# Score maxima of a graph attention: eight heads as pairs of keys, none alone, and the masks made in pieces

## The chip, the cores and the metric

The kernel runs on one core of a Trainium2 chip. The metric is the device time of one execution in microseconds (us). Three runs of the kernel before took 2290.33, 2293.35 and 2294.26 us; the median is 2293.35. A further, profiled execution took 2294.91 us.

## The reference

Four graph layers over 3125 nodes of 128 features and 100000 edges `(src, dst)`, each followed by a residual and a layer norm. The change is in the second, a multi-head attention over each node's neighbours:

```python
Q = relu(x @ query_kernel + query_bias)[row]      # row = source of an edge, and the node itself
K = relu(x @ key_kernel + key_bias)[col]          # col = its destination, and the node itself
att = jnp.sum(Qh * Kh, axis=-1)                   # 8 heads of 16 features
smax = segment_max(att, row)                      # the part that the change rewrites
sexp = exp(att - smax[row]); alpha = sexp / segment_sum(sexp, row)[row]
out = segment_sum(Vh * alpha, row) + bias
x = layernorm(x + out)
```

## The kernel before

The graph is held dense: `m.at[q, b, k]` counts the edges from query `q` of row block `b` (25 blocks of 128 queries, `SB`) to key `k`. The stages run one after another, with a barrier between them: counting the edges, the first layer (which also makes queries, keys and values), the score maxima, the attention proper, and two graph convolutions (the chain stage at the end).

`score_maxima` gives, for each query and head, the largest score over its neighbours. A score is a matmul of the queries (each fp32 number cut into bf16 pieces, `KS` = 96 rows) by the keys. Keys that are no neighbours must lose: a mask `far = relu(limit - limit*count)` (ScalarE, L1419) is large where the count is zero and is subtracted. Most heads are *paired*: keys `lo` and `hi` lie opposite each other, and `max(lo - far_a, hi - far_b) = (hi - far_b) + relu((lo - hi) - (far_a - far_b))`. So TensorE multiplies by the stored key gap `lo - hi` (L1386) and adds `-(far_a - far_b)` by a matmul with minus the identity (L1391), into one PSUM half, the low one; it puts `hi` (L1397) and `-far_b` (L1401) into the other, the high one. ScalarE rectifies the low half (L1431); VectorE adds the high half and takes the maximum in one operation (L1469), with a read of its accumulator behind it. GpSimd makes `far_a - far_b` in place, once a part (L1444).

The 1568 key pairs are done in two *parts*, of 768 and 800 pairs (`PARTS`); a part number `r` is row block `r // 2`, part `r % 2`, 50 in all. A *unit* is one head of one part. PSUM holds two units: unit `n` uses `lows[n % 2]` and `highs[n % 2]`. For unit `n` TensorE waits until unit `n - 2` is rectified before the low half, and until its maximum is taken before the high half; ScalarE's result has two buffers too (`rise`).

Two heads, 6 and 7, are *lone*: TensorE computes `lo` and `hi` without masks, two groups in place of four; ScalarE has nothing to do for them, and VectorE subtracts the mask and takes the maximum itself, once for each half (L1474, L1479), with `far_a` and `far_b`. They are done for part `r + 1` after the paired heads 1 and 3 of part `r` (`ALONE_AFTER`, the list `order`), so that GpSimd can overwrite `far_a` before the paired heads of `r + 1`. The masks of part `r + 1` are made whole: those of `far_a` (one operation for a 768 part, three for an 800 part, `key_pieces`) behind the rectification of head 0, those of `far_b` behind that of head 1. Once a block VectorE gathers the partial maxima (L1458), and in three blocks it also sums a row of the graph for the degrees (L1485).

The queries of a block are loaded ahead, the keys once, at the start, head by head in the order of `load_keys` (L1332 for gaps, L1326 for the others); TensorE waits by group of heads (`key_group`). The gaps are made and stored by the first layer for the paired heads alone (`PR = PAIRED * HD` partitions, L850).

The functions that the diff touches follow, with the lines of the profile.

Of the kernel before, what the change touches and what calls it, by code (L numbers as in the profile page):

```python
# [18 lines left out]
P = 128  # L19
# [733 lines left out]
PAIRED = 6  # L753
FINITE = 1.0e30
ALONE_AFTER = (1, 3)
# [498 lines left out]
def score_maxima(nc, m, qs, ks, kd, mall):  # L1254
# [7 lines left out]
    with ExitStack() as c2:  # L1262
# [9 lines left out]
        mx = [tail[:, P + 64 * i:P + 64 * i + 64].bitcast(F32).rearrange("p (h k) -> p h k", h=HH) for i in range(2)]  # L1272
        q = [sb2(f"q{i}", [KS, HH, P], BF16) for i in range(2)]
        far_b = [sb2(f"far_b{i}", [P, PW], BF16) for i in range(2)]
        far_a = [sb2(f"far_a{i}", [P, PW], BF16) for i in range(2)]
# [3 lines left out]
        half_scored, scored, risen, half_maxed, maxed = (sem(n) for n in "half_scored scored risen half_maxed maxed".split())  # L1279
        far_a_made, far_b_made, far_gap_made, ready = (sem(n) for n in "far_a_made far_b_made far_gap_made ready".split())  # L1280
# [8 lines left out]
        alone = list(range(PAIRED, HH))  # L1289
        order = [(0, h) for h in alone]  # L1290
        for r in range(NR):
            for h in range(PAIRED):
                order.append((r, h))
                if h in ALONE_AFTER and r + 1 < NR:
                    order.append((r + 1, alone[ALONE_AFTER.index(h)]))
        NALL = len(order)
        pairs_to, last_of = [0], {}
        for n, (r, h) in enumerate(order):
            pairs_to.append(pairs_to[-1] + (h < PAIRED))
            last_of[r] = n  # L1300
        alones_to = [n - pairs_to[n] for n in range(NALL + 1)]
        lone_at = {r: n for n, (r, h) in enumerate(order) if h >= PAIRED}
        pair_at = [n for n in range(NALL) if order[n][1] < PAIRED]

        def rise(k, w):
            return rise_a[:, 0:w] if k % 2 == 0 else pads[:, 0:w // 32, :]

        def shaped(k, a):
            return a if k % 2 == 0 else a.rearrange("p (b n) -> p b n", n=32)
# [11 lines left out]
        def load_half(eng, h, z, part, loaded):  # L1321

            for c0, c1 in key_pieces(part):
                w, at = PAIR_W[c0], FIRST[c0] * P
                src = ks[0:KS, h, at:at + 2 * w * (c1 - c0)].rearrange("r (c z n) -> r c z n", z=2, n=w)[:, :, z]
                eng.dma_start(kk[h][:, z, PAIR_AT[c0]:PAIR_AT[c1]].rearrange("r (c n) -> r c n", n=w), src).then_inc(loaded, 16)  # L1326

        def load_keys(eng, part, h):
            lo, hi = PARTS[part]
            loaded = keys_loaded[key_group(part, h)]  # L1330
            if h < PAIRED:
                eng.dma_start(kk[h][:, 0, lo:hi], kd[0:KS, h, lo:hi]).then_inc(loaded, 16)  # L1332
            else:
                load_half(eng, h, 0, part, loaded)
            load_half(eng, h, 1, part, loaded)

        def key_loads(group):
            n = 0
            for part in range(NPT):
                for h in range(HH):  # L1340
                    if key_group(part, h) == group:
                        k = len(key_pieces(part))
                        n += k + (1 if h < PAIRED else k)
            return n

        @block.sync
        def _(sp):
            def load(b, slot):
                if b >= 2:
                    sp.wait_ge(scored, last_of[NPT * (b - 2) + NPT - 1] + 1)  # L1350
# [10 lines left out]
            for h in range(PAIRED):  # L1361
                load_keys(sp, 1, h)
# [4 lines left out]
        def _(pe):  # L1367
# [4 lines left out]
            for n, (r, h) in enumerate(order):  # L1372
                b = r // NPT
                lo, w = width(r)
                pair = h < PAIRED
                if r % NPT == 0 and h in (0, PAIRED):
# [3 lines left out]
                if n >= 2:  # L1380
                    if order[n - 2][1] < PAIRED:
                        pe.wait_ge(risen, pairs_to[n - 1])
                    else:
                        pe.wait_ge(half_maxed, alones_to[n - 1])
                for c, k in columns(w):
                    last = nc.tensor.matmul(lows[n % 2][:, c:c + k], q[b % 2][:, h, :], kk[h][:, 0, lo + c:lo + c + k],  # L1386
                                            start=True, stop=not pair)
                if pair:
                    pe.wait_ge(far_gap_made, r + 1)
                    for c, k in columns(w):  # L1390
                        last = nc.tensor.matmul(lows[n % 2][:, c:c + k], minus, far_a[r % 2][:, c:c + k],  # L1391
                                                start=False, stop=True)
# [467 lines left out]
```

## Time and profile before

| | |
|---|---|
| median of 3 runs | 2293.35 us |
| profiled execution | 2294.91 us |
| its span, first to last instruction | 2293.2 us |
| TensorE (PE) matmuls busy | 1988.8 us, 87% |
| VectorE (DVE) busy | 1824.2 us, 80% |
| ScalarE (ACT) busy | 1396.5 us, 61% |
| GpSimd (POOL) busy | 539.7 us, 24% |
| mean granted TensorE clock | 0.957 of full |

Busy is the time in which an engine had an instruction at work. PEld is TensorE's loading of weights, beside its matmuls; SPq and ACTq are DMAs issued from SyncE's and ScalarE's queues. Matmuls overlap in the pipe, so the pace of TensorE is read from the starts of its groups, not from their durations. Names are the program's: `ps` is PSUM, `counts` holds several buffers, among them four heads' keys and one of the two `rise` buffers.

### The profile page before, as it was taken

The page shows a single profiled execution, that of the slowest core. Times are in us where ns is not written, and L with a number is a line of the kernel's source. Part 1 is how long each engine was busy: PE and PEld are TensorE (multiplying, and loading weights), DVE is VectorE, ACT ScalarE, POOL GpSimd, SP SyncE. Part 2 cuts the span into 40 slices and gives each one's busy share as a digit, 9 for nine tenths or more (in the row PEclk, how much of TensorE's full clock was granted, in tenths as well). Part 3 has the DMA queues.
Part 4 walks back from the last instruction along what each step waited for, and adds up shares of the span by engine and source line. Part 5 has one row for each costly group of instructions (what it writes and reads, how often), then busy time and mean ns, then how long its engine had stood idle before and what let it go on. Part 6 is the DMA issues. An engine that isn't in the chain of part 4 may idle for free. (4 is left out here: it accounts for less than half of the span.)

```text
span 2293.2 us, 39801 instructions
## 1 busy us (share of the span) xinstructions
PE 1988.8 (87%) x12771; PEld 921.8 (40%) x12772; DVE 1824.2 (80%) x2668; ACT 1396.5 (61%) x2005; POOL 539.7 (24%) x488
## 2 busy tenths in 40 slices
PE   5888888998498898999989898989898887799998
PEld 3556554666244444444432222222222222354545
DVE  7999994997388888888879999999999998442222
ACT  4998884666265665666659787878787786100000
POOL 3544542111011111111120176029302020310000
PEclk9999999999699999999999999999999999899999
DMA  0000002566500000000024444444444442100000
GB/s 22 0 0 0 0 0 84 183 230 234 130 11 8 11 8 8 11 11 8 11 57 124 113 123 108 122 115 119 115 118 115 117 111 71 38 1 1 1 10 20
DMA packets 278335, 147.14 MB, mean 64 GB/s; under 512 B 175231, under 2 KB 273941, under 8 KB 278190
## 3 DMA queue, kind: packets, MB, share of 16 engines
q1 hardware_dynamic: 275908, 144.06, 22.5%
q8 instruction: 85, 1.39, 0.3%
q10 hardware_dynamic: 2282, 1.20, 0.2%
q14 instruction: 60, 0.49, 0.1%
HBM read 103.40 MB, written 41.78 MB: 63 GB/s over the span
## 5 line engine op out<-in xcount | busy, mean ns | idle before, releaser
L1727 DVE SCALAR_TENSOR_TENSOR counts<-counts,att_a 128x1792 f32<-128x1792 f32 x263 | 530.0, 2063 | 23.8 <-ACT counts L1698 23.8
L1698 ACT ACTIVATE counts<-ps 128x896 f32<-128x896 f32 x526 | 454.4, 915 | 106.0 <-PE ps L1625 104.7
L1625 PE MATMUL ps<-att_q,att_k 99*128 99x448 bf16 x1400 | 335.9, 363 | 28.5 <-issue 24.2
L1634 PE MATMUL ps<-counts,att_v 128*32 128x448 f32 x2104 | 258.0, 563 | 39.7 <-DVE counts L1727 10.9
L499 ACT ACTIVATE counts<-ps 128x899 f32 x261 | 246.8, 946 | 43.4 <-PE ps L446 32.7
L1625 PEld LDWEIGHTS ps<-att_q,att_k 99*128 99x128 bf16 x1400 | 109.9, 99 | 356.1 <-issue 167.0
L619 PE MATMUL ps<-counts 128*128 128x512 bf16 (+1 forms) x1050 | 206.8, 358 | 18.4 <-DVE counts L687 18.4
L442 PE MATMUL ps<-hot 128*128 128x192 bf16 (+1 forms) x523 | 161.8, 327 | 56.4 <-ACT hot L502 47.3
L1444 POOL TENSOR_TENSOR max_far_a<-max_far_a,max_far_b 128x768 bf16<-128x768 bf16 (+1 forms) x50 | 83.6, 1671 | 527.3 <-DVE counts L1474 527.3
L1431 ACT ACTIVATE max_rise<-ps 128x768 f32<-128x768 f32 (+1 forms) x150 | 123.3, 822 | 132.4 <-PE ps L1391 131.6
L1469 DVE CUSTOM_DVE_ANT_1 counts<-ps,counts 128x768 f32<-128x768 f32 (+1 forms) x150 | 146.2, 975 | 72.4 <-ACT counts L1431 47.2
L417 POOL TENSOR_TENSOR counts<-counts,hot 128x29 bf16 x261 | 158.1, 606 | 188.3 <-ACT hot L502 179.0
L638 ACT ACTIVATE ch_aggt<-ps 128x512 f32<-128x512 f32 (+1 forms) x21 | 11.6, 552 | 299.2 <-PE ps L619 299.2
L1727 DVE SCALAR_TENSOR_TENSOR att_e<-att_e,att_a 128x1792 f32<-128x1792 f32 x87 | 182.5, 2098 | 5.0 <-ACT att_e L1698 5.0
L1431 ACT ACTIVATE counts<-ps 128x768 f32<-128x768 f32 (+1 forms) x150 | 122.9, 819 | 102.2 <-PE ps L1391 57.1
L1698 ACT ACTIVATE att_e<-ps 128x896 f32<-128x896 f32 x174 | 150.1, 915 | 31.9 <-PE ps L1625 31.6
L1469 DVE CUSTOM_DVE_ANT_0 max_rise<-ps,max_rise 128x768 f32<-128x768 f32 (+1 forms) x150 | 145.7, 972 | 27.7 <-ACT max_rise L1431 21.8
L1607 POOL TENSOR_TENSOR counts<-counts 112x512 f32<-112x512 f32 x7 | 145.2, 20746 | 72.2 <-DMA counts<-state 72.2
L1391 PE MATMUL ps<-max_far_a,counts 128*128 128x512 bf16 x600 | 152.2, 335 | 2.3 <-POOL max_far_a L1444 2.3
L1401 PE MATMUL ps<-max_far_b,counts 128*128 128x512 bf16 x600 | 151.1, 333 | 0.0
L619 PEld LDWEIGHTS ps<-counts 128*128 128x128 bf16 x1050 | 103.1, 98 | 117.6 <-POOL counts L646 18.8
L444 PE MATMUL ps<-hot 128*128 128x108 bf16 (+1 forms) x523 | 130.6, 260 | 0.0
(240 smaller groups left out, 3419.8 us busy)
## 6 DMA issues: line engine op xcount, KB each, us to landing
att_k<-keys SPq DMA_DIRECT2D x175, 198.0 KB
att_v<-values SPq DMA_DIRECT2D x175, 128.0 KB
counts_turned<-counts SPq DMA_DIRECT2D x25, 784.0 KB, 4.9
att_a<-counts_turned SPq DMA_DIRECT2D x175, 112.0 KB
max_q<-queries SPq DMA_DIRECT2D x25, 192.0 KB, 3.0
att_q<-queries SPq DMA_DIRECT2D x24, 173.2 KB
queries<-fl_cuts SPq DMA_DIRECT2D x24, 128.0 KB
keys<-fl_cuts SPq DMA_DIRECT2D x24, 128.0 KB
```

Of the source, the lines that this page charges most:

```text
L417: pool.tensor_tensor(column, column, shared[k % NSH], op=ALU.add).then_inc(added, 1)
L442: nc.tensor.matmul(win[:, 0:SA, ds(at, n)], row(h, u, 0), cols[:, 0:SA, :], start=z == 0, stop=z == G - 1)
L499: nc.scalar.activation(m.counts[:, :, ds(base[k % LOADED] + 1, WG - 1)], group_window(k % 4)[:, :, 1:WG], ACT.Copy).then_inc(evac, 1)
L619: last = nc.tensor.matmul(bank_agg[i % 2][:, 0:n], pieces[k % 2][:, q, b, :], m.at[:, b, at:at + n], start=b + q == 0, stop=q == 2 and b = ...
L1391: last = nc.tensor.matmul(lows[n % 2][:, c:c + k], minus, far_a[r % 2][:, c:c + k], start=False, stop=True)
L1401: last = nc.tensor.matmul(highs[n % 2][:, c:c + k], minus, far_b[r % 2][:, c:c + k], start=False, stop=True)
L1431: nc.scalar.activation(rise(k, w), shaped(k, lows[n % 2][:, 0:w]), ACT.Relu).then_inc(risen, 1)
L1469: v.tensor_tensor_reduce(out=rise(k, w), in0=shaped(k, high), in1=rise(k, w), scale=1.0, scalar=0.0, op0=ALU.add, op1=ALU.max, accum_out=t ...
L1625: last = nc.tensor.matmul(m.bank[2 * (n % NS) + z][:, 0:CW], k[i][:, 2 * h + z, :], q[:, 2 * h + z, :], start=True, stop=True)
L1634: last = nc.tensor.matmul(m.bank[2 * NS + d % 2][VW * z:VW * (z + 1), 0:CW], vv[d // 2 % DG][:, head, :], quad[(2 * SB * c + d) % NQ][:, z ...
L1698: nc.scalar.activation(e[n % NE][:, :, :], m.ps[:, 2 * (n % NS):2 * (n % NS) + 2, 0:CW], ACT.Exp).then_inc(exped, 1)
L1727: v.scalar_tensor_tensor(w, w, FINITE, a[i % DG][:, :].unsqueeze(1).to_broadcast([P, 4, CW]), op0=ALU.min, op1=ALU.mult).then_inc(weighed, 1)
```

## The change

All eight heads become paired (`PAIRED = 8`); the lone units, their order list, their two VectorE operations and the memsets of their partial maxima go. Units run in plain order, part by part, head by head. `far_a` is renamed `far_gap`. The masks of part `r + 1` are made in pieces (`mask_pieces`): four for a 768 part, behind the rectifications of heads 0 to 3 of the part before, six for an 800 part, behind those of heads 0 to 5. TensorE's wait for GpSimd's difference stands at head 0 alone. The key groups that TensorE waits for at the start are now head 0, heads 1 to 3 and 4 to 7 for the first part, and heads 0 to 3 and 4 to 7 for the second. The first layer makes and stores the gaps of all heads.

```diff
-PAIRED = 6
+PAIRED = 8
-ALONE_AFTER = (1, 3)
...
+        def mask_pieces(part):
+            return (((0, 2), (2, 3)), ((3, 4), (4, 6), (6, 7)))[part]
+
         def key_group(part, h):
-            return (3 if h < 3 or h >= PAIRED else 4) if part else 0 if h >= PAIRED else 1 if h < 2 else 2
+            return (3 if h < 4 else 4) if part else 0 if h == 0 else 1 if h < 4 else 2
...
             load(0, 0)
-            for h in alone:
-                load_keys(sp, 0, h)
-            for h in range(PAIRED):
+            for h in range(HH):
                 load_keys(sp, 0, h)
             load(1, 1)
-            for h in alone:
-                load_keys(sp, 1, h)
-            for h in range(PAIRED):
+            for h in range(HH):
                 load_keys(sp, 1, h)
...
                 if n >= 2:
-                    if order[n - 2][1] < PAIRED:
-                        pe.wait_ge(risen, pairs_to[n - 1])
-                    else:
-                        pe.wait_ge(half_maxed, alones_to[n - 1])
+                    pe.wait_ge(risen, n - 1)
...
-            make(0, 0, far_a[0], far_a_made)
-            make(0, 1, far_b[0], far_b_made)
-            for n, (r, h) in enumerate(order):
+            for z in range(2):
+                for c0, c1 in mask_pieces(0):
+                    mask(0, z, c0, c1)
+            for n in range(NALL):
+                r, h = n // HH, n % HH
                 lo, w = width(r)
-                if h < PAIRED:
-                    k = pairs_to[n]
-                    act.wait_ge(half_scored, n + 1)
-                    if k >= 2:
-                        act.wait_ge(maxed, pair_at[k - 2] + 1)
-                    nc.scalar.activation(rise(k, w), shaped(k, lows[n % 2][:, 0:w]), ACT.Relu).then_inc(risen, 1)
-                    if h == 0 and r + 1 < NR:
-                        make(r + 1, 0, far_a[(r + 1) % 2], far_a_made)
-                    if h == 1 and r + 1 < NR:
-                        make(r + 1, 1, far_b[(r + 1) % 2], far_b_made)
+                act.wait_ge(half_scored, n + 1)
+                if n >= 2:
+                    act.wait_ge(maxed, n - 1)
+                nc.scalar.activation(rise(n, w), shaped(n, lows[n % 2][:, 0:w]), ACT.Relu).then_inc(risen, 1)
+                if r + 1 < NR:
+                    pieces = mask_pieces((r + 1) % NPT)
+                    if h == 0 and r:
+                        act.wait_ge(scored, HH * r)
+                        act.wait_ge(far_gap_made, r)
+                    if h < 2 * len(pieces):
+                        mask(r + 1, h // len(pieces), *pieces[h % len(pieces)])
```

On ScalarE, in a 768 part, from the rectification of head 0 on (`ps` to `max_rise` or `counts` is a rectification, `counts` to `max_far` a mask of the next part), before:

```order
L1431 ACTIVATE max_rise<-ps 128x768
L1419 ACTIVATE max_far_a<-counts,out_norm 128x256
L1419 ACTIVATE max_far_a<-counts,out_norm 128x384
L1419 ACTIVATE max_far_a<-counts,out_norm 128x160
L1431 ACTIVATE counts<-ps 128x24x32
L1419 ACTIVATE max_far_b<-counts,out_norm 128x256
L1419 ACTIVATE max_far_b<-counts,out_norm 128x384
L1419 ACTIVATE max_far_b<-counts,out_norm 128x160
L1431 ACTIVATE max_rise<-ps 128x768
```

The same place after the change:

```order
L1393 ACTIVATE max_rise<-ps 128x768
L1380 ACTIVATE max_far_gap<-counts,out_norm 128x256
L1393 ACTIVATE counts<-ps 128x24x32
L1380 ACTIVATE max_far_gap<-counts,out_norm 128x384
L1393 ACTIVATE max_rise<-ps 128x768
L1380 ACTIVATE max_far_gap<-counts,out_norm 128x160
L1393 ACTIVATE counts<-ps 128x24x32
L1380 ACTIVATE max_far_b<-counts,out_norm 128x256
L1393 ACTIVATE max_rise<-ps 128x768
```

Three masks in a row have become one behind each rectification, and the last of the six stands behind that of head 5.

On TensorE, in an 800 part, around a lone unit before (L1386 and L1397 are the keys, L1391 and L1401 the masks; a group is two matmuls):

```order
L1391 MATMUL ps<-max_far_a,counts 128x288
L1397 MATMUL ps<-counts,max_q 128x512
L1397 MATMUL ps<-counts,max_q 128x288
L1401 MATMUL ps<-max_far_b,counts 128x512
L1401 MATMUL ps<-max_far_b,counts 128x288
L1386 MATMUL ps<-max_keys,max_q 128x512
L1386 MATMUL ps<-max_keys,max_q 128x256
L1397 MATMUL ps<-max_keys,max_q 128x512
L1397 MATMUL ps<-max_keys,max_q 128x256
L1386 MATMUL ps<-counts,max_q 128x512
L1386 MATMUL ps<-counts,max_q 128x288
L1391 MATMUL ps<-max_far_a,counts 128x512
```

After the change every unit looks like this one:

```order
L1353 MATMUL ps<-max_keys,max_q 128x512
L1353 MATMUL ps<-max_keys,max_q 128x288
L1358 MATMUL ps<-max_far_gap,counts 128x512
L1358 MATMUL ps<-max_far_gap,counts 128x288
L1364 MATMUL ps<-max_keys,max_q 128x512
L1364 MATMUL ps<-max_keys,max_q 128x288
L1367 MATMUL ps<-max_far_b,counts 128x512
L1367 MATMUL ps<-max_far_b,counts 128x288
```

The lone unit of the next part (two groups, 768 wide) no longer stands between the paired ones, and its head comes with four groups in its own part.

## Rows read from the trace of the kernel before

**Rows 1.** Busy time by window, in us; columns as in the first row.

```profile
core 0: us, PE busy (x) PEld busy (x) DVE busy (x) ACT busy (x) POOL busy (x), PEclk, DMA share, GB/s
...
599.00:1183.00 584.00, 525.19 (x2790) 248.99 (x2790) 478.12 (x1019) 357.79 (x498) 81.94 (x49) 0.97 0.06 13
...
920.00:1120.00 200.00, 184.89 (x1004) 87.41 (x1003) 169.03 (x369) 127.79 (x178) 30.09 (x18) 1.00 0.04 10
...
1960.00:2293.00 333.00, 322.77 (x1725) 172.61 (x1725) 111.28 (x287) 18.00 (x34) 35.29 (x65) 0.99 0.02 7
```

**Rows 2.** Groups, 620 to 1180 us: count | busy, mean ns | idle before.

```profile
L1469 DVE CUSTOM_DVE_ANT_1 counts<-ps,counts 128x768 f32<-128x768 f32 (+1 forms) x147 | 143.3, 975 | 69.2 <-ACT counts L1431 46.8 <-PE ps L1401 22.4
...
L1479 DVE CUSTOM_DVE_ANT_0 ps<-ps,max_far_b 128x768 f32<-128x768 f32 (+1 forms) x96 | 97.5, 1015 | 0.0
```

**Rows 3.** Waits, 600 to 1183 us: who waited for whom, us, times, longest.

```profile
PEld ps L1386 <- DVE counts L1474: 58.2, 91, 3.9
...
DVE counts L1469 <- ACT counts L1431: 47.2, 56, 1.2
```

**Rows 4.** Timeline, GpSimd, and TensorE behind it: start, us, engine, line.

```profile
1149.53 1.70 POOL L1444 TENSOR_TENSOR max_far_a<-max_far_a,max_far_b 128x800 bf16<-128x800 bf16 x1 [9.85 <-DVE counts L1474]
...
1171.93 1.70 POOL L1444 TENSOR_TENSOR max_far_a<-max_far_a,max_far_b 128x800 bf16<-128x800 bf16 x1 [9.85 <-DVE counts L1474]
...
1173.77 0.50 PE L1391 MATMUL ps<-max_far_a,counts 128*128 128x512 bf16 x2
```

**Rows 5.** Timeline of the last paired units, all engines.

```profile
1174.79 0.50 PE L1386 MATMUL ps<-counts,max_q 96*128 96x512 bf16 x2
...
1175.67 0.84 ACT L1431 ACTIVATE counts<-ps 128x800 f32<-128x800 f32 x1 [0.52 <-PE ps L1391]
...
1176.15 0.50 PE L1386 MATMUL ps<-counts,max_q 96*128 96x512 bf16 x2
...
1176.54 0.99 DVE L1469 CUSTOM_DVE_ANT_1 counts<-ps,counts 128x800 f32<-128x800 f32 x1 [0.36 <-ACT counts L1431]
...
1177.45 0.08 DVE L1469 DVE_READ_ACCUMULATOR2_ANT counts<- 128x1 f32 x1
```

**Rows 6.** Groups by shape: ScalarE's masks.

```profile
L1419 ACT ACTIVATE max_far_a<-counts,out_norm 128x768 bf16<-128x768 bf16 x25 | 25.4, 1017 | 16.1 <-PEq L767 16.1
...
L1419 ACT ACTIVATE max_far_a<-counts,out_norm 128x256 bf16<-128x256 bf16 x25 | 14.8, 590 | 0.0
```

**Rows 7.** Timeline, ScalarE, masks of an 800 part behind head 0.

```profile
821.08 0.81 ACT L1431 ACTIVATE max_rise<-ps 128x768 f32<-128x768 f32 x1 [0.73 <-PE ps L1391]
...
821.79 1.60 ACT L1419 ACTIVATE max_far_a<-counts,out_norm 128x256 bf16<-128x256 bf16 x3
...
823.29 0.79 ACT L1431 ACTIVATE counts<-ps 128x768 f32<-128x768 f32 x1
```

**Rows 8.** Timeline around a degree sum.

```profile
797.50 3.41 DVE L1485 TENSOR_REDUCE out_norm<-counts 128x1 f32<-128x3136 bf16 x1
...
801.93 0.82 PE L1386 MATMUL ps<-counts,max_q 96*128 96x512 bf16 x2 [3.56 <-DVE counts L1474]
...
807.70 0.49 PE L1401 MATMUL ps<-max_far_b,counts 128*128 128x512 bf16 x2
```

**Rows 9.** Timeline of the stage's start.

```profile
588.31 2.14 SPq L1326 DMA_DIRECT2D max_keys<-keys  x4
...
593.28 0.80 PE L1386 MATMUL ps<-max_keys,max_q 96*128 96x512 bf16 x2 [18.94 <-DMA max_keys<-keys]
...
596.98 5.92 SPq L1326 DMA_DIRECT2D max_keys<-keys  x12
...
603.41 1.40 SPq L1326 DMA_DIRECT2D counts<-keys  x3
...
610.19 0.85 PE L1386 MATMUL ps<-max_keys,max_q 96*128 96x512 bf16 x2 [6.86 <-DMA counts<-keys]
...
631.39 0.49 PE L1386 MATMUL ps<-counts,max_q 96*128 96x512 bf16 x2
```

**Rows 10.** Timeline, the last gap stores of the first layer.

```profile
581.17 4.47 ACTq L850 DMA_DIRECT2D key_gaps<-fl_qk  x6
```

More of the change, by code:

```diff
@@ L1278, in score_maxima @@
         sem = lambda name: c2.enter_context(nc.semaphore("max_" + name))
[L1279 to L1280 removed]
+        half_scored, scored, risen, maxed, far_a_made, far_b_made, far_gap_made, ready = \
+            (sem(n) for n in "half_scored scored risen maxed far_a_made far_b_made far_gap_made ready".split())
         q_loaded = [sem(f"q_loaded{i}") for i in range(2)]
@@ L1288, in score_maxima, with rise, shaped @@
         NR = NPT * SB
-        alone = list(range(PAIRED, HH))
-        order = [(0, h) for h in alone]
-        for r in range(NR):
-            for h in range(PAIRED):
[L1293 to L1297, printed above, removed]
-        for n, (r, h) in enumerate(order):
[L1299 to L1309, printed above, removed]
+        NALL = NR * HH
+        def rise(n, w):
+            return rise_a[:, 0:w] if n % 2 == 0 else pads[:, 0:w // 32, :]
+        def shaped(n, a):
+            return a if n % 2 == 0 else a.rearrange("p (b n) -> p b n", n=32)
         def width(r):
@@ L1371, in _ @@
             pe.wait_ge(ready, 1)
-            for n, (r, h) in enumerate(order):
+            for n in range(NALL):
+                r, h = n // HH, n % HH
                 b = r // NPT
                 lo, w = width(r)
-                pair = h < PAIRED
-                if r % NPT == 0 and h in (0, PAIRED):
+                if r % NPT == 0 and h == 0:
                     pe.wait_ge(q_loaded[b % 2], 16 * (b // 2 + 1))
@@ L1380, in _ @@
                 if n >= 2:
-                    if order[n - 2][1] < PAIRED:
-                        pe.wait_ge(risen, pairs_to[n - 1])
-                    else:
-                        pe.wait_ge(half_maxed, alones_to[n - 1])
+                    pe.wait_ge(risen, n - 1)
                 for c, k in columns(w):
-                    last = nc.tensor.matmul(lows[n % 2][:, c:c + k], q[b % 2][:, h, :], kk[h][:, 0, lo + c:lo + c + k],
-                                            start=True, stop=not pair)
-                if pair:
+                    nc.tensor.matmul(lows[n % 2][:, c:c + k], q[b % 2][:, h, :], kk[h][:, 0, lo + c:lo + c + k],
+                                     start=True, stop=False)
+                if h == 0:
                     pe.wait_ge(far_gap_made, r + 1)
-                    for c, k in columns(w):
-                        last = nc.tensor.matmul(lows[n % 2][:, c:c + k], minus, far_a[r % 2][:, c:c + k],
-                                                start=False, stop=True)
+                for c, k in columns(w):
+                    last = nc.tensor.matmul(lows[n % 2][:, c:c + k], minus, far_gap[r % 2][:, c:c + k],
+                                            start=False, stop=True)
                 last.then_inc(half_scored, 1)
@@ L1396, in _ @@
                 for c, k in columns(w):
-                    last = nc.tensor.matmul(highs[n % 2][:, c:c + k], q[b % 2][:, h, :], kk[h][:, 1, lo + c:lo + c + k],
-                                            start=True, stop=not pair)
-                if pair:
-                    for c, k in columns(w):
-                        last = nc.tensor.matmul(highs[n % 2][:, c:c + k], minus, far_b[r % 2][:, c:c + k],
-                                                start=False, stop=True)
+                    nc.tensor.matmul(highs[n % 2][:, c:c + k], q[b % 2][:, h, :], kk[h][:, 1, lo + c:lo + c + k],
+                                     start=True, stop=False)
+                for c, k in columns(w):
+                    last = nc.tensor.matmul(highs[n % 2][:, c:c + k], minus, far_b[r % 2][:, c:c + k],
+                                            start=False, stop=True)
                 last.then_inc(scored, 1)
@@ L1406, in _, with mask @@
         def _(act):
[L1407 removed]
+            def mask(r, z, c0, c1):
                 b, (lo, w) = r // NPT, width(r)
[L1410 to L1420 removed]
@@ new lines, in _ @@
+            for n in range(NALL):
+                r, h = n // HH, n % HH
+                lo, w = width(r)
+                act.wait_ge(half_scored, n + 1)
[9 more added lines that the diff above has]
+                        mask(r + 1, h // len(pieces), *pieces[h % len(pieces)])
```

82 lines of the change are left out of this document (24 added, 58 removed).

## The prediction

> **What bounds the kernel now.** The page's first part comes first: TensorE is busy for 87% of the span, but that is an average over stages, so I cut the span at the stage that the change rewrites. The score maxima run from about 587 to 1183 us. In their windows TensorE is busy for 525 of 584 us, VectorE for 478, ScalarE for 358, at a mean granted clock of 0.97, and the DMA is almost idle [rows 1]: three engines, each with holes. The reader is to look for who makes the holes.
>
> The groups say what a unit costs VectorE. A paired head is one operation of 0.97 us. A lone head is two operations of about 1.0 us (the second is shown), each with a read of its result behind it [rows 2]. The waits say where it hurts: TensorE stands 58.2 us at the PSUM that a lone unit's first operation still reads. Elsewhere it is ScalarE's turn: where masks stand in a row, the next rectification is late by their sum, and VectorE waits 47.2 us for it [rows 3]. So no engine is the bound; the order hands the wait round.
>
> The pace: I call two parts, one row block of 128 queries, a block. GpSimd works once a part, and its starts two parts apart give 1171.93 - 1149.53 = 22.40 us for a block [rows 4].
>
> What TensorE needs if nobody stops it is read where nobody does, in the last paired units: from 1174.79 to 1176.15, 1.36 us for four groups of 800 columns, at 2.4 GHz [rows 5]. With 768 columns it is 1.31 us in proportion.
>
> **The change, part by part.**
> Steady pace. All 16 units of a block are paired: 8 x 1.31 + 8 x 1.36 = 21.36 us of TensorE, against 12 paired and 4 lone units before (12 x 1.335 + 4 x 0.67 = 18.7 us, and 3.7 us of holes). The change gives TensorE 2.7 us more to do a block and wins only if the holes go. Do they?
>
> - VectorE: 16 x 0.97 = 15.5 us a block, before 12 x 0.97 + 4 x 2.0 = 19.6 at most. The round trip stands in rows 5: low half starts at 1174.79, rectification at 1175.67, maximum at 1176.54, closing read at 1177.45. That PSUM may be written again 0.14 us after its reader is done (GpSimd ends at 1171.93 + 1.70, TensorE goes on at 1173.77 [rows 4]), at 1177.53 + 0.14 = 1177.67; TensorE comes for it at 1174.79 + 2 x 1.36 + 0.68 = 1178.19. Slack 0.5 us.
> - ScalarE: masks of 768 and 256 columns last 1.02 and 0.59 us [rows 6], a line of 0.84 ns a column and 0.38 us fixed; so 512, 384 and 160 columns last 0.81, 0.70 and 0.51. Back to back they cost less than they last: a rectification starting at 821.08 gives way at 821.79, and three masks of 1.80 us together at 823.29 [rows 7], so 0.71 us, and 0.49, 0.60 and 0.41 us. In the 768 part a rectification with its piece is 1.20, 1.31 or 1.12 us: at most TensorE's unit. In the 800 part it is 0.74 + 0.71 = 1.45 us against 1.36, and the next 0.74 + 0.49 = 1.23: late by 0.09 us and caught up. Both are inside the slack, so I cost the masks at 0. If they cost what they last, the 768 part has 1.40, 1.51, 1.32, twice, and the 800 part 1.65, 1.43, twice: late by at most 0.7 us, 0.2 over the slack, which the next units without a mask take back.
> - GpSimd's difference for the 800 part must be there when TensorE comes to the next part's second group, 8 x 1.31 + 0.34 = 10.82 us after the part began. The last mask piece stands behind the sixth rectification: 5 x 1.31 + 0.88 + 0.71 + 0.51 = 8.65, then 0.14 us to GpSimd, 1.70 us of work, 0.14 us to TensorE = 10.63 us. In time by 0.2 us; I cost it at 0. Late by 0.3 us it would be 0.1 x 24 = 3 us.
> - The gather of a block reads 128x16 in place of 128x32, beside TensorE: 0.
>
> The Trainium skill, "VectorE: DVE Perf Modes", section on the TRN2 errata, says that operations from SBUF pay a fixed cost per instruction, on ScalarE too, and advises tiles of 512 elements or more. That speaks against pieces. Rows 6 agree that there is a fixed part, and by the rule the two more pieces a block would cost 2 x 0.28 x 24 = 13 us if ScalarE set the pace; by the slack above they cost nothing.
>
> Three blocks are different. VectorE's degree sum of 3.41 us stands in them; TensorE stopped for 3.56 us, came back at 1.2 GHz, and was at 2.4 GHz again at 807.70, 5.8 us later [rows 8]. After the change the sum holds up unit 2's maximum: it was due 1.31 + 1.72 = 3.03 us after unit 1 began and now starts at 2.76 + 3.5 = 6.2; TensorE is let on at 7.2 and was ready at 3 x 1.31 + 0.655 = 4.58: it stops for 2.6 us, not 3.6. If the clock falls again, some 5 us at half rate cost 2.4 us more (2.9 us by rows 8): 5 us a time, 15 us in all. If so short a stop leaves the clock up, it is 8 us. The nearest row is the fall at 3.56 us, so 15.
>
> From the third part to the last matmul: 24 x 21.36 + 15 = 527.6 us. Before: the third part's first paired group at 631.39 [rows 9], the last unit's end five units after 1174.79, at 1181.59: 550.2 us. **Gain 22.6 us.**
>
> Start. Now the lone heads go first, and the second part waits until 610.19 for its keys, 6.86 us, because the lone heads' twelve loads (from 596.98, 5.92 us) are issued ahead of heads 0 to 2; after it the clock is low once more [rows 9]. Changed: four loads issued from 588.31 to 590.45 led to a matmul at 593.28, 2.8 us after the last; head 0 needs two, issued by 589.3: TensorE at 592.1, with GpSimd's difference done (masks 2.5 us + 1.8, from 587.6). Unit 0 at 1.2 GHz takes 2.56 us; heads 1 to 3 are issued by 592.3 and there by 595.1. Two more units at 1.2 GHz, about 5 us until the clock rises, then 5 x 1.31: the part ends at 606.8. The second part's loads start at 596.98 as now, about 1.9 us a head (three take 1.40, one 0.5 [rows 9]); heads 0 to 3 are issued by 604.6 and there 1.6 us later, at 606.2 (now: issued by 602.9 + 3 x 1.9 = 608.6, matmul at 610.19), in time. Heads 4 to 7 are there at 613.8, TensorE at 612.3: 1.5 us of wait, then 4 x 1.36: the third part begins at 619.3, not 631.39. **Gain 12.1 us.**
>
> The first layer stores key gaps of 8 heads, not 6: a third more of those bytes, the same number of issues. The last six, of 96 partitions, take 4.47 us on ScalarE's queue ahead of the stage [rows 10]. In proportion they would end 1.5 us later; if the number of issues decides, at the same time. I take 0, bounds -0.5 and +1.5 us. The other six chunks' stores stand in SyncE's queue beside a busy TensorE: 0 likewise, at most 6 x 1.5.
>
> Sum: 34.7 us, made against the profiled execution's 2294.91 us (span 2293.2): 2260.2. The median shown is 1.56 us lower, 2258.7; I add 1.3 us for small stops at the differences: 2260.0.
>
> **Rivals.**
> 1. *ScalarE sets the pace.* If masks and rectifications do not overlap, ScalarE needs 8.46 + 2 x 1.31 and 6.16 + 4 x 1.36 in the two parts, 22.68 us a block, when no later unit makes up for it. For it: ScalarE has little air in six units of eight. Against: the overlap in rows 7, and the units without a mask. Price 24 x 1.32 = 32 us: about 2291. Half of it gives 2276.
> 2. *The clock stays up in the three blocks.* Then 15 becomes 8: 2253. For it: 2.6 us is shorter than the stop in rows 8.
> 3. *Slower: TensorE's clock gives way when it has no holes.* Today holes hide a dip; afterwards each per cent below 2.4 GHz costs 5.1 us. The gain is gone at a mean of 0.935, and the kernel is 0.2% slower from 0.926; at 0.92 it is 2301. For it: 0.97 over the stage now. Against: the full 1.00 from 920 to 1120 us, and the chain stage at the end, which runs TensorE 97% busy at 0.99 [rows 1].
> 4. *The start gains nothing*, as loads or gap stores come later than worked out: 2272.
>
> **How the numbers follow.** Forecast 0.66; rival 1 0.12, a third of it at the full price; rival 2 0.11; rival 3 0.04; rival 4 0.05; others 0.02. The forecast's own range is 2254 to 2266. The 80% range takes in rivals 2 and 4 and nearly the half price of rival 1: 2251 to 2275. A measurement of this kernel tells about 0.2% (4.6 us) from no change. Faster: 0.66 + 0.08 + 0.11 + 0.05 = 0.90; same 0.05, rival 1 at the full price and half of the others; slower 0.05.
>
> **What would show it.** Right: blocks of 21.4 us by GpSimd's starts; TensorE without holes but in three blocks; VectorE idle 0.3 to 0.4 us a unit, waiting for ScalarE or TensorE; no wait for DMA over 2 us at the start. Wrong: TensorE's high half waiting for VectorE in ordinary blocks (rival 1), a granted clock under 1.00 there (rival 3), TensorE waiting for GpSimd at each second part.

## The result, and the profile after

The changed kernel takes 2254.77 us (median of 4 runs, 2252.63 to 2258.32), against 2293.1 us before (median of 4 in the same series): a ratio of 0.9835 with a 95% interval of 0.9821 to 0.9848. It was run again in a later series and gave 2253.84 us, a ratio of 0.9841 (0.9826 to 0.9855). The forecast was 2260.0 with a range of 2251 to 2275.

The page of the changed kernel, its first part:

```profile
span 2252.7 us, 40377 instructions
PE 2001.0 (89%) x13171; PEld 980.8 (44%) x13172; DVE 1747.2 (78%) x2466; ACT 1487.4 (66%) x2155; POOL 473.2 (21%) x488
```

TensorE's share of the span has gone from 87% to 89%, an average over all stages. The windows of the stage in the changed kernel, with the columns of [rows 1]:

```profile
586.00:1146.00 560.00, 542.44 (x3208) 312.57 (x3209) 406.63 (x835) 450.62 (x648) 85.58 (x52) 0.98 0.08 19
586.00:620.00 34.00, 28.47 (x147) 15.27 (x148) 16.72 (x35) 21.31 (x32) 4.97 (x3) 0.83 0.67 159
620.00:920.00 300.00, 293.21 (x1738) 169.06 (x1736) 223.74 (x452) 245.73 (x355) 45.19 (x27) 0.99 0.04 10
920.00:1120.00 200.00, 200.00 (x1201) 116.03 (x1199) 148.15 (x309) 168.30 (x242) 31.75 (x19) 1.00 0.04 10
```

The last row answers to the window 920 to 1120 of [rows 1]: TensorE was busy for 184.89 of 200 us and is now busy for all 200.00, at full clock, while ScalarE went from 127.79 to 168.30 us and VectorE from 169.03 to 148.15. The holes have gone; TensorE alone is now the bound. What is left stands in the other two windows, 620 to 920 (6.8 us, the degree sums) and the start.

The waits say the same. Waits of the changed kernel, 620 to 1140 us: who waited for whom, us, times, longest. This answers to [rows 3].

```profile
POOL max_far_gap L1408 <- ACT max_far_b L1380: 437.9, 47, 15.2
DVE counts L1427 <- ACT counts L1393: 68.7, 185, 0.6
DVE max_rise L1427 <- ACT max_rise L1393: 60.6, 184, 0.7
...
PE ps L1364 <- DVE counts L1427: 6.8, 3, 2.3
```

TensorE waits for VectorE three times in all. Before, the longest in total of its matmuls' own waits, 600 to 1183 us, was this one, and the four longest together were 42.5 us:

```profile
PE ps L1386 <- DVE counts L1474: 16.2, 27, 3.6
```

The 58.2 us of [rows 3] are the idle time of PEld, the weight loading, at that line, while matmuls loaded before were in part still running; they overstate what TensorE stood. VectorE waits more than before, in small steps of at most 0.7 us; it is not the bound, so this costs nothing.

Where the time went. The span is 40.5 us shorter (2293.2 less 2252.7). Cut at the same events of both traces:

| stretch | before, us | after, us | difference |
|---|---|---|---|
| start to first load of the first layer (unchanged code) | 356.13 | 353.71 | -2.4 |
| first layer, to the score stage's first load | 231.49 | 230.72 | -0.8 |
| that load to the third part's first matmul | 43.77 | 32.53 | -11.2 |
| third part to the end of the last matmul | 550.20 | 522.85 | -27.35 |
| the rest | 1111.6 | 1112.9 | +1.3 |

### The profile page after: what moved, and what is told of

It reads as the page before. It is cut to its first block and busy times, and to the rows that moved or that the text cites. A ratio compares the mean times of both kernels' runs of the same rounds, so it can differ in the third digit from the quotient of the medians.

```text
span 2252.7 us, 40377 instructions
## 1 busy us (share of the span) xinstructions
PE 2001.0 (89%) x13171; PEld 980.8 (44%) x13172; DVE 1747.2 (78%) x2466; ACT 1487.4 (66%) x2155; POOL 473.2 (21%) x488
## 5 line engine op out<-in xcount | busy, mean ns | idle before, releaser
L1675 DVE SCALAR_TENSOR_TENSOR counts<-counts,att_a 128x1792 f32<-128x1792 f32 x263 | 530.6, 2063 | 24.6 <-ACT counts L1646 24.6
L1573 PE MATMUL ps<-att_q,att_k 99*128 99x448 bf16 x1400 | 337.2, 365 | 27.2 <-issue 24.6
L1427 DVE CUSTOM_DVE_ANT_1 counts<-ps,counts 128x768 f32<-128x768 f32 (+1 forms) x200 | 194.9, 974 | 77.1 <-ACT counts L1393 71.7
L1427 DVE CUSTOM_DVE_ANT_0 max_rise<-ps,max_rise 128x768 f32<-128x768 f32 (+1 forms) x200 | 194.8, 974 | 75.0 <-ACT max_rise L1393 64.8
L1393 ACT ACTIVATE max_rise<-ps 128x768 f32<-128x768 f32 (+1 forms) x200 | 164.7, 824 | 56.5 <-PE ps L1358 47.3
L1367 PE MATMUL ps<-max_far_b,counts 128*128 128x512 bf16 (+2 forms) x800 | 200.0, 331 | 0.0
L1358 PE MATMUL ps<-max_far_gap,counts 128*128 128x512 bf16 (+2 forms) x800 | 199.9, 331 | 0.0
L1393 ACT ACTIVATE counts<-ps 128x768 f32<-128x768 f32 (+1 forms) x200 | 164.2, 821 | 47.1 <-PE ps L1358 44.6
L1408 POOL TENSOR_TENSOR max_far_gap<-max_far_gap,max_far_b 128x768 bf16<-128x768 bf16 (+1 forms) x50 | 83.6, 1672 | 484.6 <-ACT max_far_b L1380 484.6
L1035 PE MATMUL ps<-counts,fl_pieces 128*128 128x512 bf16 (+1 forms) x525 | 123.7, 356 | 0.0
```

The costliest lines, as they stand in the source:

```text
L1367: last = nc.tensor.matmul(highs[n % 2][:, c:c + k], minus, far_b[r % 2][:, c:c + k], start=False, stop=True)
L1393: nc.scalar.activation(rise(n, w), shaped(n, lows[n % 2][:, 0:w]), ACT.Relu).then_inc(risen, 1)
L1427: v.tensor_tensor_reduce(out=rise(n, w), in0=shaped(n, highs[n % 2][:, 0:w]), in1=rise(n, w), scale=1.0, scalar=0.0, op0=ALU.add, op1=ALU. ...
L1573: last = nc.tensor.matmul(m.bank[2 * (n % NS) + z][:, 0:CW], k[i][:, 2 * h + z, :], q[:, 2 * h + z, :], start=True, stop=True)
L1675: v.scalar_tensor_tensor(w, w, FINITE, a[i % DG][:, :].unsqueeze(1).to_broadcast([P, 4, CW]), op0=ALU.min, op1=ALU.mult).then_inc(weighed, 1)
```

## The experiments

Each ran beside the kernel before on the same chip; a ratio is to the kernel before of its own series (2292.12 us for the first four, 2290.25 for the last four). "Block" is the time between two starts of GpSimd's difference two parts apart, in blocks without a degree sum: 22.40 us before, 21.35 after. The ratios differ by up to 0.0008 from the quotients of these medians.

### Masks whole again

```diff
-            return (((0, 2), (2, 3)), ((3, 4), (4, 6), (6, 7)))[part]
+            return key_pieces(part)
...
-                    if h < 2 * len(pieces):
-                        mask(r + 1, h // len(pieces), *pieces[h % len(pieces)])
+                    if h < 2:
+                        for c0, c1 in pieces:
+                            mask(r + 1, h, c0, c1)
```

> The changed kernel with the masks made whole again: all of one mask behind the rectification of head 0, all of the other behind head 1, everything else as changed. Theory (the pieces keep ScalarE within VectorE's slack): in a 768 part the rectification of head 1 comes 0.9 us late and that of head 2 1.8 us, the slack is 0.5, so TensorE stops for about 1.3 us there and 0.1 us in the 800 part; a block takes 22.7 us in place of 21.35 and the kernel about 2254.8 + 24 x 1.4 = 2288 us. Rival (removing the lone units is what pays, the pieces do not matter): 2255 us, blocks of 21.35 us.

Measured: 2281.77 us, ratio 0.9951 (0.9935 to 0.9968); block 22.58 us. Timeline of this kernel behind heads 0 and 1 of a 768 part: start, us, engine, line, idle before and releaser in brackets.

```profile
1016.25 1.60 ACT L1380 ACTIVATE max_far_gap<-counts,out_norm 128x256 bf16<-128x256 bf16 x3
...
1017.75 0.79 ACT L1393 ACTIVATE counts<-ps 128x768 f32<-128x768 f32 x1
...
1018.57 0.96 DVE L1428 CUSTOM_DVE_ANT_1 counts<-ps,counts 128x768 f32<-128x768 f32 x1 [1.22 <-ACT counts L1393]
...
1019.60 0.50 PE L1364 MATMUL ps<-counts,max_q 96*128 96x512 bf16 x2 [0.17 <-DVE counts L1428]
...
1020.77 0.96 DVE L1428 CUSTOM_DVE_ANT_0 max_rise<-ps,max_rise 128x768 f32<-128x768 f32 x1 [1.15 <-ACT max_rise L1393]
1020.79 0.50 PE L1353 MATMUL ps<-max_keys,max_q 96*128 96x512 bf16 x2 [0.37 <-ACT max_rise L1393]
```

With three mask operations ahead of it (1.60 us) the next rectification begins at 1017.75, VectorE idles 1.22 us before its maximum, and TensorE finds its PSUM unread. The mechanism of rival 1 is real, and the masks' new places are what keeps it away. The block came out as expected (22.58 us for 22.7), the time 6 us lower than the expected 2288. (The profile is of the longest of the four runs, 2290.93 us, the others took 2279 to 2282; in it the clock fell behind all three degree sums and they cost 15.5 us, 5 more than in the changed kernel.)

Spreading the masks is worth 27 us by the medians and by the ratios, and 24 x 1.23 = 29.5 us by the blocks. It is the place that counts more than the cutting: the masks of an 800 part are three operations here too, in a row. The 768 part in which they stand has all the holes of this block, and the 800 part, with its two whole masks of 1.02 us, has none (TensorE's low halves begin there at 1026.38, 1027.74, 1029.10, 1030.46 and 1031.83).

What is left against the kernel before, 10 to 11 us, is not won in the blocks: with whole masks they last 22.58 us against 22.40, so eight paired heads by themselves cost 0.18 us a block. It is won at the start, which this kernel shares with the changed one: the third part begins at 615.32, 32.6 us after the stage's first load, against 43.8 before.

### Pieces one rectification later

```diff
-                    if h < 2 * len(pieces):
-                        mask(r + 1, h // len(pieces), *pieces[h % len(pieces)])
+                    if 1 <= h < 2 * len(pieces) + 1:
+                        mask(r + 1, (h - 1) // len(pieces), *pieces[(h - 1) % len(pieces)])
```

> The changed kernel with every mask piece one unit later (behind heads 1 to 6, and 1 to 4). Theory (GpSimd's difference for the 800 part is in time by 0.2 us only): it comes 1.31 us later, TensorE waits 1.1 us at the second group of each 800 part: 25 x 1.1 = 27 us, about 2282 us, blocks of 22.45 us. Rival (the difference has more room than worked out, or VectorE and ScalarE hold the pace and hide it): 2255 to 2265 us.

Measured: 2279.06 us, ratio 0.9937 (0.9920 to 0.9953); block 22.37 us. Timeline of this kernel where an 800 part begins:

```profile
1015.40 1.70 POOL L1408 TENSOR_TENSOR max_far_gap<-max_far_gap,max_far_b 128x800 bf16<-128x800 bf16 x1 [11.39 <-ACT max_far_b L1380]
...
1017.15 0.51 PE L1358 MATMUL ps<-max_far_gap,counts 128*128 128x512 bf16 x2 [0.85 <-POOL max_far_gap L1408]
```

One unit later is 1.31 us; TensorE stands 0.85 us, and a block is 1.02 us longer. The changed kernel therefore has GpSimd's difference ready only 0.2 to 0.3 us ahead of its reader, as forecast (0.2). All pieces were moved, so 24 us (by the medians, and 24 x 1.02 by the blocks) hang on one unit's delay of them.

### The second part's keys in one group

```diff
-            return (3 if h < 4 else 4) if part else 0 if h == 0 else 1 if h < 4 else 2
+            return 3 if part else 0 if h == 0 else 1 if h < 4 else 2
```

> The changed kernel with one key group for all heads of the second part, so that TensorE waits for all of its 32 loads before it begins that part. Theory (the start gained because the second part's first heads are waited for alone): TensorE waits 7.3 us at the second part, does not wait 1.6 us later, and comes back at the lower clock for some 5 us: plus 6 to 8.5 us, about 2262 us. Rival (the start gained because the lone units went, the order and grouping of the loads did nothing): 2255 us.

Measured: 2264.2 us, ratio 0.9884 (0.9868 to 0.9901). Timeline of TensorE in this kernel:

```profile
609.56 0.84 PE L1353 MATMUL ps<-counts,max_q 96*128 96x512 bf16 x2 [7.29 <-DMA max_keys<-keys]
...
616.02 0.50 PE L1364 MATMUL ps<-counts,max_q 96*128 96x512 bf16 x2
```

TensorE waits 7.29 us for all eight heads, then works at 1.2 GHz (a granted clock of 0.51 from 610 to 616 us, two matmuls of a group in 0.84 us in place of 0.50) until 616.02. That costs 9.4 us by the medians, somewhat more than the expected 6 to 8.5, and 8.7 us by the first block of the profile. The same two things made up the start of the kernel before [rows 9].

The wait goes with the number of loads in the group that TensorE waits for ahead of the second part: 16 in the changed kernel, without a wait; 18 in the kernel with seven paired heads below, a wait of 2.63 us; 24 before, 6.86 us; 32 here, 7.29 us. A lone head takes six of these loads and a paired one four, so fewer lone heads help as the new split does. With seven paired heads and the groups of before the third part begins here:

```profile
624.18 0.49 PE L1386 MATMUL ps<-counts,max_q 96*128 96x512 bf16 x2
```

That is 35.2 us after that kernel's first load, against 43.8 before and 32.5 in the changed kernel.

### Degree sums in pieces

```diff
-                    if b % 4 == 0 and FIRST[NCH - 1] + b // 4 - 1 < SB:
-                        i = FIRST[NCH - 1] + b // 4 - 1
-                        v.tensor_reduce(m.out_norm[:, i:i + 1], m.at[:, i, 0:NP], axis=AX.X, op=ALU.add)
+                i, u = FIRST[NCH - 1] + b // 4 - 1, part * HH + h - 1
+                if b and b % 4 == 0 and i < SB and u > 0:
+                    if u <= NPC:                         # NPC = 8 pieces of PC = 392
+                        v.tensor_reduce(sums[:, u - 1:u], m.at[:, i, (u - 1) * PC:u * PC], axis=AX.X, op=ALU.add)\
+                         .then_inc(summed, 1)
+                    elif u == NPC + 1:
+                        v.wait_ge(summed, NPC * (b // 4))
+                        v.tensor_reduce(m.out_norm[:, i:i + 1], sums[:, :], axis=AX.X, op=ALU.add)
```

> The changed kernel with each of VectorE's three degree sums of 3136 columns cut into eight sums of 392 columns, one behind each of eight maxima, and a last sum over the eight results. Theory (the three sums cost 4.1, 4.0 and 2.4 us by the blocks they stand in, by a stop of 2.3 us and a fallen clock after two of them): a piece of 0.45 us goes into VectorE's idle 0.34 to 0.36 us and its slack of 0.5 us, TensorE does not stop, the clock stays up, minus 9 to 10.5 us: 2245 us. Rival (the pieces add up to more than the slack, as eight times 0.1 us plus fixed costs): 2250 us or more.

Measured: 2244.84 us, ratio 0.9786 (0.9769 to 0.9802). The three blocks last 21.34 or 21.35 us like the others. Timeline of VectorE in this kernel, in the first of them:

```profile
684.87 0.56 DVE L1438 TENSOR_REDUCE counts<-counts 128x1 f32<-128x392 bf16 x1
685.34 0.95 DVE L1431 CUSTOM_DVE_ANT_1 counts<-ps,counts 128x768 f32<-128x768 f32 x1
...
686.21 0.56 DVE L1438 TENSOR_REDUCE counts<-counts 128x1 f32<-128x392 bf16 x1
```

Eight pieces of 0.56 us are 4.5 us of VectorE where one sum was 3.41 us, and yet the kernel is 11 us faster by the ratios (0.0049 of 2292), 10 us by the medians: each piece fills the 0.3 to 0.4 us for which VectorE idles in a unit, within the 0.5 us of slack.

### The wider gap stores alone

```diff
-        PR = PAIRED * HD
+        PR = HEADS * HD
...
-    kd = dram("key_gaps", [KS, PAIRED, PAIRS], BF16)
+    kd = dram("key_gaps", [KS, HEADS, PAIRS], BF16)
```

> The kernel before with one edit: the first layer makes and stores the key gaps of all eight heads (128 partitions) in place of six (96); the score maxima still read those of six. The forecast put the wider stores at 0 us, with bounds of -0.5 and +1.5 us. Theory (the number of issues decides, not the bytes): within 1 us of the kernel before, the last six stores on ScalarE's queue at 3.7 us together as in the changed kernel (4.47 us with 96 partitions). Rival (this is where the changed kernel's unforecast 2 to 4 us came from, as its first layer began 2.4 us earlier and its stage 3.2 us earlier): 2 to 3 us faster than before. Rival 2 (bytes decide): 1.5 us slower, up to 9.

Measured (edit made in the kernel before): 2290.7 us, ratio 1.0000 (0.9991 to 1.0009). The last six stores, of 128 partitions, in this kernel; the row answers to [rows 10]:

```profile
576.32 5.77 ACTq L850 DMA_DIRECT2D key_gaps<-fl_qk  x6
```

The same six took 4.47 us with 96 partitions [rows 10], and with 128 they took 3.67 us in the changed kernel, 4.02 us in its second profile and 5.77 us here, where 3.7 was expected: the figure moves by more between executions than by the width. The time of the whole does not move by 0.1%. The term of 0 us holds, and the rival that the stores explain the unforecast microseconds falls.

### Seven paired heads and one lone

```diff
-PAIRED = 6
+PAIRED = 7
...
-ALONE_AFTER = (1, 3)
+ALONE_AFTER = (3,)
```

> The kernel before with seven paired heads and one lone head in place of six and two; masks whole, as before. TensorE needs 7 x (1.31 + 1.36) + 2 x 0.67 = 20.0 us a block. Theory (each cause of holes costs by itself): masks made whole cost 1.22 us a block, as eight paired heads with whole masks showed (22.58 against 21.36), and before's other 2.5 us of holes belong to its four lone units, 0.62 us each, which is just what a lone unit saves TensorE; so blocks of 20.0 + 1.2 + 1.25 = 22.5 us and a time within 0.4% of before, 2284 to 2300. Rival (lone units are free where there is only one a part, as VectorE then has air): blocks of 21.2 us, 2263 or less, and then one lone head with masks in pieces would beat the changed kernel.

Measured (edit made in the kernel before): 2294.68 us, ratio 1.0020 (1.0011 to 1.0029); block 22.77 us. Timeline of this kernel behind the masks and at a lone unit:

```profile
1096.91 0.50 PE L1397 MATMUL ps<-counts,max_q 96*128 96x512 bf16 x2 [0.17 <-DVE counts L1469]
...
1099.11 0.51 PE L1397 MATMUL ps<-max_keys,max_q 96*128 96x512 bf16 x2 [0.49 <-DVE counts L1469]
...
1099.84 0.99 DVE L1474 CUSTOM_DVE_ANT_0 ps<-ps,max_far_a 128x800 f32<-128x800 f32 x1
...
1100.76 1.03 DVE L1479 CUSTOM_DVE_ANT_0 ps<-ps,max_far_b 128x800 f32<-128x800 f32 x1
...
1101.70 0.95 DVE L1469 CUSTOM_DVE_ANT_0 max_rise<-ps,max_rise 128x768 f32<-128x768 f32 x1
```

TensorE's stops at 1096.91 and 1099.11 come from the masks, as in the first experiment. From 1099.84 VectorE spends 1.86 us on the lone unit's two operations, and the next unit's maximum begins only at 1101.70.

TensorE needs 20.0 us of a block here, so 2.77 us are holes. Whole masks account for 22.58 - 21.36 = 1.22 us of them, by the first experiment; the other 1.55 us fall to two lone units, 0.78 us each. In the kernel before it was (3.70 - 1.22) / 4 = 0.62 us. Both are found by subtraction and take for granted that the two causes add up; with 0.62 us a lone unit the expectation had 22.5 us a block, 0.27 too little. By these estimates a lone unit saves TensorE 0.67 us and costs it 0.6 to 0.8 us of holes, so about nothing is won by it. That the time hardly moved has two main parts: the blocks cost 24 x 0.37 = 8.9 us more, and the start, 35.2 us in place of 43.8, gave 8.6 us back.

One kernel was not run: six paired heads and two lone ones, with the masks spread out. By the same subtraction its block would take 22.40 - 1.22 = 21.2 us (an estimate), no more than the changed kernel's 21.35. So no run shows that removing the lone heads is worth anything in the blocks; what is shown there is the worth of the masks' places with all heads paired.

### Sums in pieces, and one more key group

The degree sums as above, and the second part's head 4 in a group of its own:

```diff
-            return (3 if h < 4 else 4) if part else 0 if h == 0 else 1 if h < 4 else 2
+            return (3 if h < 4 else 4 if h < 5 else 5) if part else 0 if h == 0 else 1 if h < 4 else 2
```

> The changed kernel with the degree sums in eight pieces (2244.8 us, run before) and, in addition, the second part's head 4 with a key group of its own, so that TensorE need not wait there for the loads of heads 5 to 7. Theory: the wait of 1.6 us for the DMA at head 4 goes away entirely, as three more heads of TensorE's time cover those loads: about 2243. Rival: the loads come at their own pace and TensorE waits for head 5 instead, by 1.6 us less what head 4's unit takes: no change to 0.3 us.

Measured: 2239.81 us, ratio 0.9780 (0.9768 to 0.9793). TensorE at head 5 of the second part in this kernel (head 4 begins without a wait at 607.68):

```profile
607.68 0.50 PE L1357 MATMUL ps<-max_keys,max_q 96*128 96x512 bf16 x2
...
609.76 0.51 PE L1357 MATMUL ps<-max_keys,max_q 96*128 96x512 bf16 x2 [0.55 <-DMA max_keys<-keys]
```

With only the sums in pieces the wait was 1.95 us, at head 4; here 0.55 us are left, at head 5, and the first block lasts 22.07 us, not 23.46. So the truth lies between the two expectations: the wait moved one head on and shrank by 1.4 us, about one unit of TensorE's work. In time, against the kernel with the sums alone, this shows as 0.9780 beside 0.9786, which the intervals do not separate. Against the changed kernel in the same series it is 14.0 us faster. It is the fastest version run.

### The changed kernel a second time

> The changed kernel unedited, beside the others on the same chip: 2253 to 2258, that is 38 us less than before, so that the stages ahead of the score maxima can be compared between two executions of one program. If the first layer again begins some 2.4 us earlier than in the kernel before, this belongs to the program; if it begins at another time, it is variation between executions.

Measured: 2253.84 us, ratio 0.9841 (0.9826 to 0.9855). The first load of the first layer, in the first and the second profile of the changed kernel and in that of the wider gap stores:

```profile
353.71 0.41 SPq L891 DMA_DIRECT2D fl_qk<-in_L_gnn_rel_emb  x1
```

```profile
354.94 0.41 SPq L891 DMA_DIRECT2D fl_qk<-in_L_gnn_rel_emb  x1
```

```profile
354.83 0.41 SPq L892 DMA_DIRECT2D fl_qk<-in_L_gnn_rel_emb  x1
```

The three kernels with the score stage of before began it at 354.83, 356.13 and 357.46, the seven profiles with the new one at 353.01, 353.05, 353.61, 353.71, 353.79, 353.81 and 354.94, in code that none of them changes. Half of the 2.4 us is gone in the second profile, so part of it is variation between executions; but six of the seven are earlier than each of the three. Four of the six (353.01, 353.05, 353.61, 353.79) come from another chip than the last four experiments, whose own profiles overlap (354.83 and 357.46 against 353.81 and 354.94). Whether a microsecond or two belongs to the program stays open.

## Why the prediction was right, and where it missed

**Steady pace: right.** Forecast 21.36 us a block; measured, from the two last starts of the 800 part, 1127.21 - 1105.87 = 21.34 us. The two rows, and TensorE where the next part begins, answer to [rows 4]:

```profile
1105.87 1.70 POOL L1408 TENSOR_TENSOR max_far_gap<-max_far_gap,max_far_b 128x800 bf16<-128x800 bf16 x1 [11.49 <-ACT max_far_b L1380]
...
1127.21 1.70 POOL L1408 TENSOR_TENSOR max_far_gap<-max_far_gap,max_far_b 128x800 bf16<-128x800 bf16 x1 [11.49 <-ACT max_far_b L1380]
...
1129.27 0.50 PE L1358 MATMUL ps<-max_far_gap,counts 128*128 128x512 bf16 x2
```

GpSimd ends at 1128.91, its semaphore takes 0.14 us, and TensorE's group begins at 1129.27: in time by 0.2 us, as worked out.

**The PSUM slack: right.** The last units, which answer to [rows 5]:

```profile
1136.61 0.84 ACT L1393 ACTIVATE counts<-ps 128x800 f32<-128x800 f32 x1 [0.52 <-PE ps L1358]
...
1137.48 0.99 DVE L1427 CUSTOM_DVE_ANT_1 counts<-ps,counts 128x800 f32<-128x800 f32 x1 [0.36 <-ACT counts L1393]
...
1138.40 0.08 DVE L1427 DVE_READ_ACCUMULATOR2_ANT counts<- 128x1 f32 x1
...
1139.13 0.50 PE L1364 MATMUL ps<-max_keys,max_q 96*128 96x512 bf16 x2
```

VectorE is done at 1138.48, the bank may be written at 1138.62, and TensorE comes for it at 1139.13: 0.51 us, forecast 0.5. That TensorE shows no wait in the ordinary blocks settles the masks' term of 0. The Trainium skill, "VectorE: DVE Perf Modes", section on the TRN2 errata, states a fixed cost per instruction and advises tiles of 512 elements or more. The fixed part is there: the 392-column sums last 0.56 us each, 4.5 us together against 3.41 us. But they lay beside TensorE and the kernel became 10 to 11 us faster. Of the masks only that of the 768 part was cut further, two more operations a block, which lay beside TensorE as well. (The forecast's price for a late difference, 0.1 x 24, is 2.4 us and not 3; it enters no sum.)

**The degree-sum blocks: mis-sized.** This is the step that failed, and the largest error. Forecast: TensorE stops 2.6 us and then works some 5 us at half rate, 5 us a block, 15 in all. Measured by the starts of GpSimd: 4.1, 4.0 and 2.4 us, 10.5 in all. TensorE in the three blocks, first group after the sum, answering to [rows 8]:

```profile
689.30 0.50 PE L1364 MATMUL ps<-max_keys,max_q 96*128 96x512 bf16 x2 [2.26 <-DVE counts L1427]
...
690.03 0.85 PE L1353 MATMUL ps<-max_keys,max_q 96*128 96x512 bf16 x2
...
693.23 0.53 PE L1358 MATMUL ps<-max_far_gap,counts 128*128 128x512 bf16 x2
...
778.79 0.82 PE L1364 MATMUL ps<-max_keys,max_q 96*128 96x512 bf16 x2 [2.26 <-DVE counts L1427]
...
868.18 0.50 PE L1364 MATMUL ps<-max_keys,max_q 96*128 96x512 bf16 x2 [2.26 <-DVE counts L1427]
868.52 0.49 PE L1367 MATMUL ps<-max_far_b,counts 128*128 128x512 bf16 x2
```

The profile gives the stop as 2.26 us of idle time; by the starts of the groups it is 2.43 us, 0.2 us shorter than the forecast 2.6, and the third block, where the clock stayed up, is longer by just that. The low clock lasts 3.2 to 3.4 us and not 5, as in the granted clock (0.50) of this window:

```profile
690.00:693.00 3.00, 3.00 (x11) 1.37 (x9) 1.15 (x5) 1.96 (x4) 0.09 (x1) 0.50 0.00 0
```

And it came twice of three times: after 868.18 the groups go on at 0.49 us. So of the 4.5 us that were forecast too much, 0.5 belong to the stop and 4.0 to the clock (3.2 us lost to it in all, for some 7.2). The forecast took "falls always" and gave rival 2 "falls never"; each was right for a part of the blocks. [rows 8] is one of three such stops of 3.56 us in the kernel before: the low clock lasted 4.4, 5.8 and 6.3 us behind them, so its length could be seen to vary. The experiment with the sums in pieces confirms that the 10.5 us are the sums': it takes away 10 to 11 us.

**The 1.3 us for small stops: wrong**, by all of it; there were none.

**The start: right but for 0.9 us.** Forecast from the stage's first load to the third part 31.7 us, measured 32.53. TensorE in the changed kernel, answering to [rows 9]:

```profile
589.23 0.80 PE L1353 MATMUL ps<-counts,max_q 96*128 96x512 bf16 x2 [16.99 <-DMA counts<-keys]
...
592.62 0.82 PE L1353 MATMUL ps<-counts,max_q 96*128 96x512 bf16 x2 [0.67 <-DMA counts<-keys]
...
597.71 0.50 PE L1353 MATMUL ps<-counts,max_q 96*128 96x512 bf16 x2
...
604.26 0.50 PE L1353 MATMUL ps<-counts,max_q 96*128 96x512 bf16 x2
...
611.50 0.51 PE L1353 MATMUL ps<-max_keys,max_q 96*128 96x512 bf16 x2 [1.63 <-DMA max_keys<-keys]
...
616.96 0.49 PE L1353 MATMUL ps<-counts,max_q 96*128 96x512 bf16 x2
```

The wait of 6.86 us has gone from the second part's first head; 1.63 us at head 4 stand in its place (forecast 1.5). The 0.9 us lie in the loads of heads 4 to 7, for which TensorE waits. They were all issued by 610.03, 25.6 us after the first load, where the forecast had 24.6 (613.8 - 1.6 - 587.6), because one issue in the queue was long, the second of these two of the same shape:

```profile
597.74 0.43 SPq L1311 DMA_DIRECT2D counts<-key_gaps  x1
...
599.63 1.36 SPq L1311 DMA_DIRECT2D counts<-key_gaps  x1
```

All seven profiles with the new start have one such delay of about 1 us among the second part's loads, each at a head of its own. The first part was late too: its first matmul came 4.8 us after the first load, not 4.5, and the second part began 0.6 us later than forecast. Had it been on time, TensorE would only have waited longer at head 4, so this cost nothing.

**The gap stores: right**, at 0 (ratio 1.0000), by an experiment that changes nothing else.

**The sum.** Of the span's 40.5 us, 34.7 were forecast ahead of the small stops. The difference of 5.8 is made of: +4.5 the degree sums, +0.25 the pace, -0.9 the start, +3.2 ahead of the stage and -1.3 behind it. The last two stand in stretches that no term of the forecast touched. Executions of one program differ there by a like amount (first layer 230.7 and 228.2 us in the two profiles of the changed kernel), but for the stretch ahead of the stage this need not be all, as the ten profiles above show: its 3.2 us stay unexplained. So the largest part of the error is a mis-sized term, the clock behind the degree sums.

**The rivals.** ScalarE as the bound: excluded, TensorE waits nowhere in the ordinary blocks and VectorE's waits for ScalarE are at most 0.7 us; but whole masks bring it. The clock giving way with no holes: excluded, 1.00 from 920 to 1120 us. The start gaining nothing: excluded, 11.2 us.

## What to carry to other kernels

Before making the busiest engine busier, price its holes: here TensorE got 2.7 us more to do a block and 3.7 us of holes went, and its own pace, read from a stretch in which nobody stops it, forecast the block to 0.1%. Work of an engine off the bound is best spread out, in pieces that fit that engine's idle gap per unit, even where the pieces cost more together; the slack of the buffers (here 0.5 us) says how large a piece may be. When a change has several parts, run each alone before giving one of them the credit: all heads paired with the masks whole makes the blocks 0.18 us slower, the masks' places make them 1.23 us faster, the loads ahead of the second part bring 11 us at the start, and the masks' places with the lone heads kept were not run.

## What the runs showed of the hardware

A stop of TensorE of the same length, 2.26 us, was followed by 1.2 GHz in some blocks and not in others. Blocks with such a stop were 4.0 to 4.1 us longer with the fall and 2.43 us longer without it; over the two profiles of the changed kernel and the one with a single key group there were nine stops, five with the fall and four without, at different blocks in the two profiles of one program. The low clock lasted 3.2 to 3.6 us after these five. In the kernel with whole masks, in which TensorE has two small holes (0.3 and 0.5 us) right ahead of the stop, three more stops of 2.26 us were all followed by it, for 6.3 to 6.4 us, and the blocks were 5.1 to 5.2 us longer. Its granted clock behind the first of them:

```profile
692.00:698.00 6.00, 5.76 (x19) 2.72 (x20) 3.00 (x8) 2.04 (x3) 0.00 (x0) 0.50 0.00 0
```

So a stop of this length has to be priced as a chance, from 2.4 to 5.2 us. Behind the stops of 3.56 us in the kernel before the low clock lasted 4.4 to 6.3 us, and behind the 7.29 us wait for keys 6.5 us.

The time that six stores of the same shape took on ScalarE's queue varied between 3.67 and 5.77 us from one execution to another.
